# Moments by the aggregate instruction, a new order of VectorE's steps, and the second bias as a matmul in the mixer and feed-forward stage

## The edit

The mean and variance come from `bn_aggr` in place of six small operations a sequence. VectorE's statistics of sequence i+1 and the bias step `mixer_z` stand ahead of the normalising multiplies. GpSimd's addition of `fb2bc` is gone; TensorE starts each output bank with a bf16 matmul of ones and three bf16 rows that sum to the bias, made once in the set-up.

```diff
+        def ln_moments_of(dve, v, n):
+            wait_apart(dve, consts, (ln_stats[v], n + 1), *([(ln_done[v], n)] if not isinstance(n, int) or n else []))
+            for t in range(T):
+                last = dve.bn_aggr(aggr[:, v, t, :], stats[v][:, t, :])
+            last.then_inc(ln_moments[v], 1)
+
+        def ln_variance(dve, v, n):
+            dve.wait_ge(ln_moments[v], n + 1)
+            dve.tensor_scalar(veps[:, v, :], aggr[:, v, :, 1], EPS, None, ALU.add).then_inc(ln_veps[v], 1)
...
             for t in range(T):
-                last = dve.tensor_scalar(dst[:, t, 0:D], x[:, t, :], nmean[:, v, t:t + 1], rstd[:, v, t:t + 1],
-                                         ALU.add, ALU.mult)
+                last = dve.tensor_scalar(dst[:, t, 0:D], x[:, t, :], aggr[:, v, t, 0:1], rstd[:, v, t:t + 1],
+                                         ALU.subtract, ALU.mult)
...
                     ln_power(pool, 1, j)
-                if live(j):
-                    wait_apart(pool, consts, (ln_done[1], j + 1))
-                    pool.tensor_tensor(x_of(j), x_of(j), fb2bc[:, :].unsqueeze(1).to_broadcast([P, T, D]),
-                                       ALU.add).then_inc(f_bias, 1)
...
             def ffn_out(i, u, ts):
+                if 0 in ts:
+                    after(pe, f_x, i - 1)
+                    pe.matmul(fo_ps[u][:, :], ones_bf[:, :], fb2rows[:, :].unsqueeze(1).to_broadcast([P, T, D]),
+                              start=True, stop=False)
                 pe.wait_ge(f_gelu, HC * (i + 1))
                 for t in ts:
                     for c in range(HC):
                         last = pe.matmul(fo_ps[u][:, t * D:t * D + D], hid[u][:, c, t * P:t * P + P], bw2T[:, c, :],
-                                         start=(c == 0), stop=(c == HC - 1))
+                                         start=False, stop=(t == T - 1 and c == HC - 1))
...
                 dve.wait_ge(consts, 3)
+                dve.tensor_copy(fb2part[:, 0, :], fb2bc[:, :]).then_inc(rows_done, 1)
+                dve.wait_ge(rows_done, 1)
+                dve.tensor_copy(fb2rows[0:1, :], fb2part[0:1, 0, :])
+                dve.tensor_tensor(fb2rest[:, 0, :], fb2bc[:, :], fb2part[:, 0, :], ALU.subtract).then_inc(rows_done, 1)
+                dve.wait_ge(rows_done, 2)
+                dve.tensor_copy(fb2part[:, 1, :], fb2rest[:, 0, :]).then_inc(rows_done, 1)
+                dve.wait_ge(rows_done, 3)
+                dve.tensor_copy(fb2rows[32:33, :], fb2part[32:33, 1, :])
+                dve.tensor_tensor(fb2rest[:, 1, :], fb2rest[:, 0, :], fb2part[:, 1, :], ALU.subtract)\
+                    .then_inc(rows_done, 1)
+                dve.wait_ge(rows_done, 4)
+                dve.tensor_copy(fb2rows[64:65, :], fb2rest[64:65, 1, :]).then_inc(rows_done, 1)
...
             def mixer_ffn(i, u):
                 if live(i - 2):
                     mixer_y(i - 2, u)
+                if normed(i + 1):
+                    ln_statistics(dve, 0, i + 1, x_normed(i + 1),
+                                  loaded(i + 1, 1 - u) if live(i + 1) else (f_x, 1))
+                if live(i - 1):
+                    mixer_z(i - 1, 1 - u)
                 if normed(i):
                     after(dve, a_y, i - 1)
                     ln_apply(dve, 0, i, x_normed(i), xn[u], 2)
-
-                if normed(i + 1):
-                    ln_statistics(dve, 0, i + 1, x_normed(i + 1),
-                                  loaded(i + 1, 1 - u) if live(i + 1) else (f_x, 1))
                 if live(i - 2):
                     ln_statistics(dve, 1, i - 2, x_of(i - 2), (a_x, i - 1))
-                if live(i - 1):
-                    mixer_z(i - 1, 1 - u)
-                if live(i - 2):
-                    ln_halves(dve, (1, i - 2))
+                    ln_moments_of(dve, 1, i - 2)
                 if live(i - 1):
                     mixer_bc(i - 1, 1 - u)
                 if live(i - 2):
-                    ln_means(dve, (1, i - 2))
+                    ln_variance(dve, 1, i - 2)
                 if live(i - 1):
                     mixer_sum(i - 1)
-                if live(i - 2):
-                    ln_variance(dve, (1, i - 2))
                 if normed(i + 1):
-                    ln_halves(dve, (0, i + 1))
-                    ln_means(dve, (0, i + 1))
+                    ln_moments_of(dve, 0, i + 1)
                 if live(i - 4):
                     dve.wait_ge(f_out, i - 3)
-                    dve.wait_ge(f_bias, i - 3)
                     dve.tensor_tensor(x_of(i - 4), x_of(i - 4), fo_ps[u][:, :].rearrange("p (t d) -> p t d", d=D),
                                       ALU.add).then_inc(f_x, 1)
                 if live(i - 2):
                     ln_apply(dve, 1, i - 2, x_of(i - 2), xn2, 1)
                 if normed(i + 1):
-                    ln_variance(dve, (0, i + 1))
+                    ln_variance(dve, 0, i + 1)
```

More of the change, by code:

```diff
@@ L90, in build @@
         fb2bc = sb("fb2bc", [P, D])
+        fb2part = sb("fb2part", [P, 2, D], BF16)
+        fb2rest = sb("fb2rest", [P, 2, D])
+        fb2rows = sb("fb2rows", [P, D], BF16)
         lblock = sb("lblock", [P, NH, HD])
@@ L104, in build @@
         stats = [sb(f"stats{v}", [P, T, 6]) for v in range(2)]
[L105 to L109, removed]
         veps = sb("veps", [P, 2, T])
@@ L248, in build @@
         cast_done = sem("cast_done")
+        rows_done = sem("rows_done")
         setup_T = sem("setup_T")
@@ L255, in build @@
         ln_stats = sem2("ln_stats")
-        ln_both = sem2("ln_both")
         ln_moments = sem2("ln_moments")
@@ L285, in build @@
         f_out = sem("f_out")
-        f_bias = sem("f_bias")
         f_x = sem("f_x")
@@ L559, in _ @@
             pool.memset(ones8[:, :], 1.0)
+            pool.memset(fb2rows[:, :], 0.0)
             pool.memset(eps[:, :], EPS)
@@ L932, in lay_out @@
                 pe.wait_ge(setup_copied, 7)
+                pe.wait_ge(rows_done, 5)
             def mixer(i):
@@ L1293, in _ @@
             ln_statistics(dve, 0, 0, x_of(0), loaded(0, 0))
-            ln_moments_of(dve, (0, 0))
+            ln_moments_of(dve, 0, 0)
+            ln_variance(dve, 0, 0)
             pipeline(dve, 4, 4, mixer_ffn, early=2)
```

## What the kernel has to compute

```python
def layernorm(x):                      # eps = 1e-5, no scale or shift
    return (x - mean(x)) / sqrt(var(x) + eps)

def mixer(x):                          # W1 128x128, W2 and W3 128x16
    B, C = x @ W2 + b2, x @ W3 + b3
    delta = softplus(x @ W1 + b1)
    return x * delta * sum_n(B * C)    # y = einsum('bln,bldn->bld', C, x*delta*B)

def ffn(x):                            # weights binarized to alpha*sign(w), hidden width 512
    h = gelu(einsum('bsd,hd->bsh', x, bw1) + b1)
    return einsum('bsh,dh->bsd', h, bw2) + b2      # this b2 is fb2 in the kernel

x = x + mixer(layernorm(x))
x = x + ffn(layernorm(x))
x = x + attention(layernorm(x))        # linear attention, second stage
x = x + experts(layernorm(x))          # 8 experts, top 2, third stage
```

## The kernel as it stood

| | before |
|---|---|
| median of 3 runs | 1146.97 us (1146.07 to 1149.06) |
| profiled execution, its own time | 1148.02 us |
| its span in the profile | 1146.4 us |
| TensorE busy over the span | 1046.4 us (91%) |
| VectorE busy over the span | 867.3 us (76%) |
| GpSimd busy over the span | 577.1 us (50%) |
| ScalarE busy over the span | 558.8 us (49%) |

### One profiled run, no edit

How to read it: one execution, slowest core, us unless ns; L and a number is a source line. 1 busy time by engine, 2 the same in 40 slices (tenths; PEclk the granted TensorE clock), 3 DMA queues, 4 the chain that set the end, 5 groups by cost and what they waited for, 6 DMA issues and landing times.

```text
span 1146.4 us, 25766 instructions
## 1 busy us (share of the span) xinstructions
PE 1046.4 (91%) x7479; PEld 907.6 (79%) x7480; DVE 867.3 (76%) x2760; ACT 558.8 (49%) x1272; POOL 577.1 (50%) x630
## 2 busy tenths in 40 slices
PE   3799999999999999349999999899999899999995
PEld 3466666666666666339999999899999899999994
DVE  5899996799999999427677686676766676776763
ACT  2577877445554454325354454444544444544442
POOL 3344454448888888642445444344443344444433
PEclk9999999999999999659999999999999899999997
DMA  5100000001111111166323223123232132222221
GB/s 156 33 1 0 0 0 23 33 20 57 51 42 49 54 54 51 54 172 133 83 29 72 45 30 83 27 30 83 28 83 33 22 84 29 32 29 29 30 31 14
DMA packets 75198, 54.69 MB, mean 48 GB/s; under 512 B 7220, under 2 KB 69896, under 8 KB 75144
## 3 DMA queue, kind: packets, MB, share of 16 engines
q0 software_dynamic: 26848, 30.03, 14.0%
q1 hardware_dynamic: 48296, 24.05, 7.8%
HBM read 26.90 MB, written 27.16 MB: 47 GB/s over the span
## 4 chain that ended last, share of the span: by engine, by line
PE 48%; issue 4%; DMA 4%; POOL 3%; DVE 0%; ACTq 0%; POOLq 0%; ACT 0%; SPq 0%; DVEq 0%
PE ps L1127 10%; PE ps L1129 10%; PE ps L1128 10%; PE ps L1114 3%; PE ps L1115 3%; PE ps L1116 3%; PE ps L1137 2%; PE ps L1139 2%; PE ps L1138 2%; DMA region<-dispatched 2%; POOL dispatched L641 2%; DMA out_dram<-region,ids_cur 1%; PE ps L1103 1%; PE ps L1145 1%; POOL out_dram L684 0%
## 5 line engine op out<-in xcount | busy, mean ns | idle before, releaser
L1127 PE MATMUL ps<-g1h,wh 128*128 128x256 f32 x1072 | 316.6, 295 | 7.8 <-ACT region L862 6.7
L684 POOL DMA_INDIRECT out_dram<-region,ids_cur x134 | 212.5, 1586 | 188.1 <-DVE region L1516 162.6
L1129 PE MATMUL ps<-g1h,wl 128*128 128x256 f32 x1072 | 304.9, 284 | 0.0
L1128 PE MATMUL ps<-g1l,wh 128*128 128x256 f32 x1072 | 304.4, 284 | 0.0
L1127 PEld LDWEIGHTS ps<-g1h,wh 128*128 128x128 f32 x1072 | 205.0, 191 | 9.6 <-ACT region L862 8.4
L1128 PEld LDWEIGHTS ps<-g1l,wh 128*128 128x128 f32 x1072 | 205.4, 192 | 0.0
L1129 PEld LDWEIGHTS ps<-g1h,wl 128*128 128x128 f32 x1072 | 204.8, 191 | 0.0
L641 POOL DMA_INDIRECT dispatched<-xrow,idx x128 | 128.8, 1006 | 45.6 <-issue 31.6
L867 ACT ACTIVATE region<-ps,ebias 128x256 f32<-128x256 f32 x67 | 31.9, 476 | 242.3 <-PE ps L1139 242.3
L856 ACT ACTIVATE region<-ps,ebias 128x256 f32<-128x256 f32 x268 | 113.1, 476 | 68.6 <-PE ps L1116 68.4
L1505 DVE TENSOR_TENSOR g2l<-region,g2h 128x256 fp32r<-128x256 f32 x268 | 115.1, 429 | 9.3
(11 more groups left out here) (190 smaller groups left out, 2297.5 us busy)
## 6 DMA issues: line engine op xcount, KB each, us to landing
region<-dispatched SPq DMA_DIRECT2D x67, 132.0 KB
wraw<-in_L_ffn_W_dram POOLq DMA_DIRECT2D x8, 1024.0 KB
dispatched<-padrow SPq DMA_DIRECT2D x8, 660.0 KB, 6.8
xres<-in_L_attn_x_dram SPq DMA_DIRECT2D x16, 256.0 KB, 2.7
wraw<-in_L_ffn_W_dram POOLq DMA_DIRECT2D x16, 256.0 KB
out_dram<-xres SPq DMA_DIRECT2D x16, 256.0 KB, 2.5
out_dram<-region,ids_cur POOLq DMA_INDIRECT x134, 3.3
dispatched<-xrow,idx POOLq DMA_INDIRECT x128, 2.3
```

Source lines behind the costliest of these rows:

```text
L684: pool.indirect_dma_start(out=out, out_offset=bass.IndirectOffsetOnAxis(ap=ids_cur[:, s:s + 1], axis=0), in_=yout[:, s, :], in_offset=None ...
L1127: pe.matmul(bank, wh[p][:, at2:at2 + P], g1h[:, k, :], start=(k == 0), stop=False)
L1128: pe.matmul(bank, wh[p][:, at2:at2 + P], g1l[:, k, :], start=False, stop=False)
L1129: last = pe.matmul(bank, wl[p][:, at2:at2 + P], g1h[:, k, :], start=False, stop=(k == EC - 1))
```

## Expected

The prediction took VectorE to bound the first stage before and TensorE after; 8 to 9 us from the steps, about 1 us lost in set-up and perhaps one won in fill and drain gave 1147 less 8.5, about 1138.5 us, within 1133 to 1144.

## Timing with the edit

The edit saved 0.74% of the run time.

The changed kernel takes 1140.26 us, the kernel before 1148.01 us (medians of 20 runs each; 1133.61 to 1146.98 and 1144.15 to 1157.39). The ratio is 0.9926, with a 95% interval of 0.9908 to 0.9945: about 8.5 us, or 0.74%, faster (the medians themselves lie 7.75 us apart, within the interval). The profiled execution took 1143.07 us, its span is 1141.5 us.

What follows compares the result with a forecast made beforehand.

Steps and rivals of the forecast that it cites:

- VectorE's 2.2 us: First stage: total VectorE saving per sequence from the change, more than can be kept because TensorE comes next.
- 0.9 us on the bias addition: First stage: VectorE time per sequence regained by taking the bias addition from GpSimd, about 0.9 us.
- 1.05 us on the mixer addition: First stage: VectorE saving per sequence from moving the multiplies on xn away from GpSimd's mixer addition, 1.05 us.
- The wait of 0.22 us: First stage: wait of the multiplies on xn for rstd, 0.22 us per sequence, which the change ends.
- strongest way to a slower kernel: First stage: GpSimd's mixer addition slows statistics and bias step, TensorE waits about 0.6 us a step: 1156 us; slower 0.05.
- The new pace, "about 9.8 us, 0.7 less": Steady first stage: the step becomes TensorE's, about 9.8 us, 0.7 less than about 10.47 us.
- TensorE's wait as 0.9 us: First stage: TensorE's waiting for VectorE, about 0.9 us a sequence, from 12 waits totalling 10.9 us in 120 us.
- the new matmul as 0.25 us: First stage: cost on TensorE of one bf16 bias matmul of 512 columns, estimated at 0.25 us.
- 8 to 9: First stage: total gain of 8 to 9 us over the twelve or so full steps.
- The set-up, "loses about 1 us": Set-up: the seven added dependent operations cost about 1 us.
- Fill and drain, "may win one": First stage's pipeline fill and drain: may win about 1 us.
- The moments, "perhaps 0.1 us": First stage: fewer small moment operations save VectorE perhaps 0.1 us a sequence, as they start only some 0.08 us apart.

## Review

### Why the prediction was right in its sum, and wrong in the size of four of its terms

The main cause: before, VectorE set the pace of the first stage with a step of 10.48 us, and part of that was lost to two GpSimd additions that ran beside its multiplies. The change takes one of them away and moves the other beside operations that it doesn't slow. VectorE then needs less than TensorE, and TensorE's own work, 9.52 us a step, is the new limit. With the new matmul left out of the changed kernel the step fell by that matmul's 0.21 us, to 9.31 us, so TensorE does set it.

**What sets the pace before and after.** The prediction said VectorE before and TensorE after, so that most of VectorE's 2.2 us would not be kept. That held. (The prediction wrote 10.47 us for the step; its two starts, 98.42 and 108.90 us, give 10.48.) TensorE is busy 28.95 of 29 us after the change, and VectorE waits 1.2 us a step.

**What GpSimd costs VectorE.** The prediction put 0.9 us on the bias addition and 1.05 us on the mixer addition. The multiplies of the mixer result fell from 2.03 to 1.14 us and the normalising ones on xn from 2.16 to 1.11 us: right to the tenth. The wait of 0.22 us ahead of the latter is gone too, as forecast. The Trainium skill ("SBUF — State Buffer", "Who interferes with whom") says that a VectorE instruction with two SBUF inputs contends with a GpSimd instruction that reads SBUF, that one with at most one SBUF input, outside the two-port modes, does not, and that `tensor_scalar` can enter those modes, which contend as well. The traces agree: the multiplies of the mixer result have two SBUF inputs and took 2.03 us beside GpSimd, those on xn are `tensor_scalar` and took 2.16 us, while statistics and bias step have one, and kept their 0.87 us beside the mixer addition. The prediction's strongest way to a slower kernel was that these two would be slowed, and it did not come.

**The new pace, "about 9.8 us, 0.7 less".** Too small a gain: it was 0.96 us. The sum took TensorE's wait as 0.9 us and the new matmul as 0.25 us. By the starts of the groups, the distance from the mixer's matmuls to the next transposes fell from 2.18 us (101.56 to 103.74) to 1.09 us (101.54 to 102.63), so the wait was worth 1.09 us, the draining of the pipeline included; the two groups of transposes, from their starts to the next group's, gave 0.09 us more; the matmul takes 0.21 us from its start to the next, and 0.01 us is rounding. 1.09 + 0.09 - 0.21 - 0.01 = 0.96. Eleven of the fifteen steps between the first and the last feed-forward addition are full ones and gave 10.5 us; the last four, where the pipeline drains, gave 0.2. Together that is 10.6 us (145.1 to 134.5 us), where the prediction had 8 to 9.

**The set-up, "loses about 1 us".** This failed: it is the one term where a whole mechanism was missing. It ended 5.7 us late: 1.7 us by the new dependent operations, and 4.0 us because the reordered step 1 holds the multiplies of sequence 1 (15.55 us in place of 11.25) behind the statistics, which wait for the DMA of sequence 2, and the bias step. The diff showed that, but the sum looked only at the steady stage. With the old order put back in the first two steps alone, the set-up started at 19.7 us again in place of 23.5, and the last addition came 2.2 us earlier, with 1.7 us of the rest lost to TensorE's lower clock.

**Fill and drain, "may win one".** Between the end of the set-up and the first addition the kernel won 3.7 us (29.0 to 25.3 us). Of this, 1.7 us is the first feed-forward layer, 3.98 us in place of 5.68, at the higher of TensorE's two clock levels, as far as the length of equal work tells. That is luck and not the change: in the changed kernel without its bias matmul the same layer started 0.33 us later and took 5.68 us. The other 2.0 us lie ahead of that layer (0.6) and behind it (1.4), where the steps are shorter already.

**The moments, "perhaps 0.1 us".** None of it shows: alone, the aggregate instruction made the step 0.03 us longer, and the change with the old moments ran at 9.53 us a step.

The misses cancel: + 5.7 - 3.7 - 10.6 = - 8.6 us by the traces, against - 8.5 us forecast. That the step would change its limit from VectorE to TensorE was understood; that the sum came out to the tenth was luck. Without the clock's 1.7 us the same traces give - 6.9 us, and the two medians lie 7.75 us apart.

**What the parts give.** They do not add. The bias matmul alone made the kernel 0.74% faster and the order alone 0.68%, each about as much as everything together, because either one takes VectorE close to or under TensorE's limit. With the order alone the step is 9.67 us, set by a loop of the transposes, ScalarE's logarithm, VectorE's mixer operations and multiplies, in which one VectorE operation takes 1.27 us beside GpSimd's bias addition and 0.69 without it.

What stays open: why the step alternates between 9.98 and 9.52 us with the bias matmul alone, and what of the 4.0 us in step 1 is the DMA and what the bias step.

### What to carry to other kernels

Before counting an engine's savings, find how much the next engine has left, from start to start of its groups and not from its listed waits, and follow the loop over all engines back to where it began; two changes that lift the same limit do not add. When the order of a software pipeline's steps is changed, walk through the first steps: an operation moved ahead may wait there for a DMA that the steady stage never notices, and it is cheap to keep the old order for those steps.

### What the runs showed of the hardware

Four VectorE multiplies of 128x128 in f32 took 1.11 us alone and 2.16 us with a GpSimd addition of 1.27 us beside them, so 1.05 us or most of the addition's length was lost, while four statistics of the same size took 0.87 us in both cases. The forecast counted on both, and named the second as its main risk. A bf16 matmul of 512 columns held TensorE for 0.21 us, from its start to the next one's (99.54 to 99.75 us), where the prediction had estimated 0.25. The Trainium skill ("TensorE: Matmul & The Clock Gate", "Back-to-back issue gap") gives about 216 ns for a single one of that width, which agrees. In the profile the granted clock can stand at 1.00 where the work runs at half speed: eight matmuls that take 1.25 us in the steady stage took 2.50 us at 42.99 us of the changed kernel, recorded at 1.00. The length of equal work is the safer reading.
